# An S4D convolution with a LoRA FFN on one core: table setup in batches of 4, 8, 8 and 12 heads instead of 8, 16 and 8

## The diff under test

The batches are 4, 8, 8 and 12 heads. Ahead of the first K product the selection matmuls keep their place, but the lag-0 matmuls are gone: D is added when K is copied out of PSUM, by one engine (VectorE), and each group of four heads is stored by one DMA. The decay tables of both sides are grown by the same instructions. GpSimd takes part of the coefficient algebra and the first batch's coarse angles; VectorE takes the low parts of the weights (four instructions of 128x512), the masks and the first `u_lo`. Angles of the later batches move into steps 0, 3 and 4, their sines into steps 0 and 4 (heads 12 to 31 in step 4), their tables into steps 1, 5 and 6, and their K products into steps 2, 6 and 8. The Toeplitz block of head 0 is loaded in two parts and its first part is convolved first. The loop begins at step 10 instead of 6.

```diff
-BATCHES = ((0, 8), (8, 24), (24, H))
+BATCHES = ((0, 4), (4, 12), (12, 20), (20, H))
...
-        k_ps = [ffn_ps[:, 1, 0, 0:2 * P], pick_ps[:, 0:4 * P], pick_ps[:, 0:2 * P]]
+        first_k_ps = ffn_ps[:, 1, 0, 0:FINE]
+        k_ps = pick_ps[:, :].rearrange("p (g h b) -> p g h b", g=G, h=GH)
...
-        LOOP = (3, 15)
+        LOOP = (5, 15)
...
+            def store_k(n):
+
+                first, last = BATCHES[n]
+                sp.wait_ge(k_ready, n + 1)
+                for g in range(first // GH, last // GH):
+                    rows = kpad[g * GH:(g + 1) * GH, P:].rearrange("h (a b) -> h a b", b=FINE)
+                    sp.dma_start(rows, k_sb[:, g, :]).then_inc(k_stored[n], 16)
+
+            row = kpad[0:1, :]
+            store_k(0)
             sp.wait_ge(zeros_stored, 16)
-            for p in range(2):
-                sp.wait_ge(first_k_stored[p], 16)
-                load_t(p, p)
-            store_k(0, (2, 3))
+            sp.wait_ge(k_stored[0], 16)
+            sp.dma_start(t_raw[:, 0, 0:P], bass.AP(row.tensor, row.offset + 1, [[1, P], [1, P]])).then_inc(
+                first_block_loaded, 16)
+            sp.dma_start(t_raw[:, 0, P:], bass.AP(row.tensor, row.offset + 1 + P, [[1, P], [1, L - P]])).then_inc(
+                t_loaded[0], 16)
+            load_t(1, 1)
             for p in range(2):
                 load_x(p, p)
...
+                    store_k(max(1, (s - 3) // 2))
                 if here(s + 2, inner):
                     sp.wait_ge(u_lo_ready, s + 1)
                     load_u(s + 2, p)
                     sp.wait_ge(t_lo_ready, s + 1)
-                    if not inner and s in (0, 1):
-                        sp.wait_ge(first_k_stored[s + 2], 16)
                     if inner:
-                        for stored_k in k_stored:
-                            sp.wait_ge(stored_k, 16 * GH)
+                        for n, (first, last) in enumerate(BATCHES):
+                            sp.wait_ge(k_stored[n], 16 * (last - first) // GH)
+                    elif s + 2 in (4, 12):
+                        sp.wait_ge(k_stored[(s + 2) // 4 // 2 + 1], 32)
                     load_t(s + 2, p)
-                if not inner and 2 <= s < 6:
-                    store_k(s // 2, ((0, 1), (2, 3))[s % 2])
...
+            hs = slice(*BATCHES[0])
+            heads = BATCHES[0][1] - BATCHES[0][0]
+            pool.wait_ge(turn16_ready, 1)
+            P_.tensor_tensor(ang_c[:, hs], turn[:, 1, hs].rearrange("p (h o) -> p h o", o=1).broadcast_to([P, heads, COARSE]),
+                             coarse.rearrange("p (o n) -> p o n", o=1).broadcast_to([P, heads, COARSE]),
+                             ALU.mult).then_inc(pool_step, 1)
+            pool.wait_ge(pool_step, done + 1)
+            P_.tensor_scalar(ang_c[:, hs], ang_c[:, hs], const[:, C_OFF:C_OFF + 1], 1.0, ALU.add, ALU.mult).then_inc(pool_step, 1)
+            pool.wait_ge(pool_step, done + 2)
+            P_.tensor_scalar(sin_c[:, hs], ang_c[:, hs], MAGIC, 1.0, ALU.add, ALU.mult).then_inc(pool_step, 1)
+            pool.wait_ge(pool_step, done + 3)
+            P_.tensor_scalar(sin_c[:, hs], sin_c[:, hs], -MAGIC, 1.0, ALU.add, ALU.mult).then_inc(pool_step, 1)
+            pool.wait_ge(inv_a2_ready, 1)
+            P_.tensor_tensor(gain[:, :, :], gain[:, :, :],
+                             inv_a2[:, :].rearrange("p (a h) -> p a h", a=1).broadcast_to([P, 3, H]),
+                             ALU.mult).then_inc(gain_ready, 1)
+            pool.wait_ge(pool_step, done + 4)
+            P_.tensor_tensor(ang_c[:, hs], ang_c[:, hs], sin_c[:, hs], ALU.subtract).then_inc(ang_ready, 1)
             done += 4
-            pool.wait_ge(pool_step, done)
-            for j in range(J):
-                P_.tensor_scalar(mask[:, j], len_f[:, :], const[:, C_STEP + j:C_STEP + j + 1], None,
-                                 ALU.is_gt).then_inc(mask_ready, 1)
...
+            def decays(first, last, done):
                 hs = slice(first, last)
...
-                            grown.then_inc(ready, 1)
-                pool_steps[0] = done
-
-            pool_steps = [done]
+                for n in range(5):
+                    w = 1 << n
+                    sides = slice(0, 2) if n < 4 else slice(1, 2)
+                    count = sides.stop - sides.start
+                    base = decay[:, sides, hs] if n == 0 else pw[:, sides, n, hs]
+                    pool.wait_ge(pool_step, done)
+                    if n < 4 and first == 0:
+                        whole = decay[:, :, :] if n == 0 else pw[:, :, n]
+                        P_.tensor_tensor(pw[:, :, n + 1], whole, whole, ALU.mult).then_inc(pool_step, 1)
+                        done += 1
+                    P_.tensor_tensor(
+                        amp[:, sides, hs, w:2 * w], amp[:, sides, hs, 0:w],
+                        base.rearrange("p a (h o) -> p a h o", o=1).broadcast_to([P, count, last - first, w]),
+                        ALU.mult).then_inc(amp_c_ready if n == 4 else pool_step, 1)
+                    done += n < 4
+                return done
+
             pool.wait_ge(decay_ready, 1)
-            decays(*BATCHES[0])
-            hs = slice(*BATCHES[0])
-            pool.wait_ge(sin_ready, 1)
-            pool.wait_ge(amp_c_ready, 1)
-            P_.tensor_tensor(amp_c[:, hs], amp_c[:, hs], sin_c[:, hs], ALU.mult).then_inc(table_ready, 1)
-            split_u(0, 0)
+            done = decays(*BATCHES[0], done)
+            pool.wait_ge(u_lo_ready, 1)
             split_u(1, 1)
-
-            pool.wait_ge(w_hi_ready, 2)
-            P_.tensor_tensor(w_lo[:, :, 0:L], w_raw[:, :, :], w_hi[:, :, 0:L].bitcast(f32), ALU.subtract).then_inc(w_ready, 1)
-            decays(*BATCHES[1])
+            done = decays(*BATCHES[1], done)
             pool.wait_ge(t_lo_ready, 1)
             split_t(1, 1)
-            decays(*BATCHES[2])
...
-            steps(pool, split, 2, H)
+            split(2, 0, False)
+            split(3, 1, False)
+            split(4, 0, False)
+            done = decays(*BATCHES[2], done)
+            split(5, 1, False)
+            done = decays(*BATCHES[3], done)
+            steps(pool, split, 6, H)
...
-                first, last = (h // GH for h in BATCHES[n])
-                act.wait_ge(k_done, n + 1)
-                for h in channels:
-                    rows = slice(h * COARSE, (h + 1) * COARSE)
-                    own = k_ps[n][rows].rearrange("p (m x b) -> p m x b", x=2 * P // FINE, b=FINE)[:, :, h::3 * GH, :]
-                    to = k_sb[rows, first:last, :].rearrange("p (m r) b -> p m r b", r=2)
-                    A.activation(to, own, ACT.Copy).then_inc(k_ready_act, 1)
             sines(0)
+            for p in range(2):
+                split_u(p, p, 16)
+            act.wait_ge(w_loaded, 16)
+            for j in range(J):
+                A.activation(w_hi[:, j, 0:L], w_raw[:, j], ACT.Copy).then_inc(w_hi_ready, 1)
             act.wait_ge(picked, 2)
             A.activation(lora_b[0:3 * E * R, :], pick_ps[0:3 * E * R, :], ACT.Copy, scale=SCALING).then_inc(lora_b_hi, 1)
+            act.wait_ge(first_block_loaded, 16)
+            A.activation(t_hi[:, 0, 0:P], t_raw[:, 0, 0:P], ACT.Copy).then_inc(first_block_hi, 1)
+            act.wait_ge(t_loaded[0], 16)
+            A.activation(t_hi[:, 0, P:], t_raw[:, 0, P:], ACT.Copy).then_inc(t_hi_ready, 1)
+            split_t(1, 1, 16)
             A.activation(lora_b[LORA_K - 2:LORA_K, :], b_raw[LORA_K - 2:LORA_K, :], ACT.Copy).then_inc(lora_b_hi, 1)
             act.wait_ge(picked, 3)
             A.activation(w_hi[:, :, L:], pick_a_ps, ACT.Copy).then_inc(w_hi_ready, 1)
-            act.wait_ge(w_loaded, 16)
-            A.activation(w_hi[:, :, 0:L], w_raw[:, :, :], ACT.Copy).then_inc(w_hi_ready, 1)
...
-            sines(1)
-            sines(2)
...
-                if not inner and s in (2, 4):
-                    k_out(s // 2, (2, 3))
+                if not inner and s == 0:
+                    sines(1)
+                if not inner and s == 4:
+                    sines(2)
+                    sines(3)
...
+            V.scalar_tensor_tensor(turns16, turns, float(FINE), m, ALU.mult, ALU.subtract).then_inc(turn16_ready, 1)
...
+            t_n = did(V.tensor_tensor(cos_less_one, decay[:, 0], cos1[:, :], ALU.mult))
+            t_i = did(V.tensor_tensor(tmp[5][:, :], decay[:, 0], half[:, 1], ALU.mult))
             after(t_e)
...
+            dve.wait_ge(gain_ready, 1)
+            after(t_i)
+            t_p = did(V.tensor_tensor(prod[:, 1], gain[:, 1:3], pair(tmp[5]), ALU.mult))
...
+            t_n = did(V.tensor_tensor(tmp[6][:, :], cos_less_one, em1[:, :], ALU.add))
+            after(t_n)
+            t_n = did(V.tensor_tensor(prod[:, 0], gain[:, 0:2], pair(tmp[6]), ALU.mult))
+            after(t_n)
+            t_p = did(V.tensor_tensor(coef[:, :, :], prod[:, 0], prod[:, 1], ALU.add))
...
             def sides(n):
                 hs = slice(*BATCHES[n])
```

(225 more changed lines are left out.)

229 lines of the change are left out of this document (66 added, 163 removed).

## The program it belongs to

```python
# conditioning: H = 32 heads, N = 64 modes, L = 512, batch 128
dt = exp(log_dt); A = -exp(log_A_real) + 1j * A_imag; dtA = A * dt[:, None]
Cs = Cc * (exp(dtA) - 1.0) / A
K = 2.0 * einsum('hn,hnl->hl', Cs, exp(dtA[:, :, None] * arange(L))).real
u_m = u * mask                      # mask: position < length of the row
y = (causal convolution of u_m with K, by head) + u_m * D[:, None]
y = y * mask
# FFN on y, with 4 active experts of rank 8 and a softmax router
base = y @ W_base.T + b_base
z = einsum('bth,erh->bter', y, lora_A[active])
alpha = softmax(log(prior + 1e-12) + y @ router_W.T + router_b)   # the active ones
out = x + base + einsum('bteo,bte->bto', einsum('bter,eor->bteo', z, lora_B[active]) * 2.0, alpha)
```

## Where the time went without the edit

| | before |
|---|---|
| time, median of 3 runs | 216.98 us (216.01 to 217.26) |
| the profiled execution | span 211.8 us |
| busy: PE, PEld | 191.8 us (91%), 180.6 us (85%) |
| busy: VectorE, ScalarE, GpSimd | 130.7 us (62%), 98.8 us (47%), 105.0 us (50%) |
| 140 to 200 us, the loop | PE busy 60.0 us with 441 matmuls, 39 to a head: 5.3 us a head |
| 0 to 10 us | PE busy 2.98 us, VectorE 6.83 us |

### Profiler output for the unedited kernel

One profiled execution on the slowest core, in us unless ns is written; L12 is line 12 of the kernel. 1 busy time (PEld: TensorE's weight loads), 2 busy tenths in 40 slices (PEclk: granted clock), 3 DMA queues, 4 the chain that ended last, 5 costly groups with the idle time before them and its releaser, 6 DMA issues.

```text
span 211.8 us, 4437 instructions
## 1 busy us (share of the span) xinstructions
PE 191.8 (91%) x1303; PEld 180.6 (85%) x1303; DVE 130.7 (62%) x363; ACT 98.8 (47%) x278; POOL 105.0 (50%) x118
## 2 busy tenths in 40 slices
PE   0688709979999999999999999999999999999992
PEld 0465609979999999999999999999999999999991
DVE  4999996866465555546556655556555555555653
ACT  2552233544454555555555555555555555555331
POOL 3789958804444444444444444444444444544000
PEclk9999955999999999999999999999999999999999
DMA  3900804306737565565565565565666665566332
GB/s 99 336 34 10 239 4 149 102 0 199 197 111 243 164 212 183 196 206 185 202 194 197 203 197 194 193 199 199 200 192 195 193 204 196 194 198 211 99 110 99
DMA packets 20788, 35.67 MB, mean 168 GB/s; under 512 B 3574, under 2 KB 3990, under 8 KB 20652
## 3 DMA queue, kind: packets, MB, share of 16 engines
q1 hardware_dynamic: 20780, 35.58, 52.6%
HBM read 27.10 MB, written 8.47 MB: 168 GB/s over the span
## 4 chain that ended last, share of the span: by engine, by line
PE 77%; DVE 17%; issue 1%; ACT 1%; DMA 1%; DVEq 0%
PE ffn_ps L841 44%; PE conv_ps L827 26%; PE ffn_ps L856 4%; DVE ang_c L581 3%; PE zt_ps L851 2%; DVE sin_f L670 1%; DVE amp_f L672 1%; DVE amp_c L666 1%; DMA modes<-modes_in 1%; DVE o_sb L729 1%; DVE ang_c L584 1%; DVE ang_f L602 1%; DVE c L758 1%; DVE ang_c L590 1%; ACT c_hi L472 1%
## 5 line engine op out<-in xcount | busy, mean ns | idle before, releaser
L331 POOL TENSOR_TENSOR u_lo<-u_raw,u_hi 128x512 fp32r<-128x512 f32 x32 | 41.4, 1295 | 80.2 <-ACT u_hi L398 80.2
L841 PE MATMUL ffn_ps<-w_hi,c_hi 128*128 128x292 f32 (+1 forms) x256 | 78.7, 307 | 0.2 <-DVE o_sb L729 0.2
L841 PE MATMUL ffn_ps<-w_hi,c_lo 128*128 128x292 f32 (+1 forms) x256 | 74.2, 290 | 0.0
L841 PE MATMUL ffn_ps<-w_lo,c_hi 128*128 128x292 f32 (+1 forms) x256 | 73.9, 289 | 0.0
L841 PEld LDWEIGHTS ffn_ps<-w_hi,c_hi 128*128 128x128 f32 x256 | 48.6, 190 | 0.5 <-issue 0.3
L841 PEld LDWEIGHTS ffn_ps<-w_lo,c_hi 128*128 128x128 f32 x256 | 48.7, 190 | 0.0
L841 PEld LDWEIGHTS ffn_ps<-w_hi,c_lo 128*128 128x128 f32 x256 | 48.5, 189 | 0.0
L335 POOL TENSOR_TENSOR t_lo<-t_raw,t_hi 128x512 fp32r<-128x512 f32 x31 | 40.4, 1303 | 4.2 <-DVE t_lo L717 2.0
L760 DVE TENSOR_TENSOR c_lo<-c,c_hi 128x512 fp32r<-128x512 f32 x32 | 22.2, 692 | 27.6 <-ACT c_hi L472 27.6
L827 PE MATMUL conv_ps<-u_hi,t_lo 128*128 128x512 f32 (+3 forms) x128 | 27.1, 335 | 5.9 <-DVE t_lo L717 5.9
L402 ACT ACTIVATE t_hi<-t_raw 128x512 fp32r<-128x512 f32 x32 | 20.2, 630 | 19.5 <-DMA t_raw<-kpad 19.5
(11 more groups left out here) (144 smaller groups left out, 205.7 us busy)
## 6 DMA issues: line engine op xcount, KB each, us to landing
u_raw<-u_in SPq DMA_DIRECT2D x32, 256.0 KB, 3.1
t_raw<-kpad SPq DMA_DIRECT2D x32, 256.0 KB, 3.7
x_sb<-x_in SPq DMA_DIRECT2D x32, 256.0 KB, 3.1
out<-o_sb SPq DMA_DIRECT2D x32, 256.0 KB, 2.0
w_raw<-wt_in SPq DMA_DIRECT2D x1, 1024.0 KB, 7.3
la<-la_in SPq DMA_DIRECT2D x1, 256.0 KB
lb<-lb_in SPq DMA_DIRECT2D x1, 256.0 KB
const<-const_in SPq DMA_DIRECT2D x1, 160.5 KB, 2.4
```

Of the source, the lines that this page charges most:

```text
L331: P_.tensor_tensor(u_lo[:, p], u_raw[:, p], u_hi[:, p].bitcast(f32), ALU.subtract).then_inc(u_lo_ready, 1)
L841: mm = nc.tensor.matmul(ffn_ps[:, p, bank, 0:cols.stop - cols.start], cc[:, p, j * P:(j + 1) * P], w[:, j, cols], start=(n == 0 and j == 0 ...
```

## A guess before measuring

TensorE, full from about 37 us, was taken as the bound: 216.98 us less 10.6 of setup and clock gains plus 7 of added stalls gives 213.4 us, range 208.5 to 218; chances 0.73 faster, 0.12 same, 0.15 slower.

## Measured

Change in run time: +11.4%.

The changed kernel takes 241.8 us (median; 240.9 to 244.6), against 216.8 us for the kernel before on the same chip: 1.114 times as long (95% interval 1.109 to 1.120), 25 us slower. The forecast was 213.4 us. The profile after is that of the slowest of the four executions, which the ratio leaves out, and the two profiled spans differ by 30.7 us where the medians differ by 25.0: the traces are read for where the time goes, the times for how much.

The account below looks back on a forecast made before the run.

Parts of the forecast that it names:

- the first K product: Setup: 4 heads, half the decay instructions on GpSimd and a shorter coefficient chain start it at 14.8 instead of 16.89 us.
- the first Toeplitz load: Setup: the first load of a Toeplitz block comes at 17.5 instead of 19.81 us.
- the wait of 5.93 us for the low part of head 0's block: Setup: TensorE waits behind VectorE's angles of heads 8 to 31; the new order puts the low part right after its load.
- The first FFN: End of setup: starts at about 26.5 instead of 36.09 us, 9.6 us gained.
- The 1 us more for the slow FFN matmuls: TensorE from 32 to 37.5 us, at granted clock 0.50: its FFN matmuls at full clock gain 1 us more.
- one dependence for the stores: Head 4's K, stored only in step 2, must be read back before its convolution: 3 us more.
- The angles, sines and tables inside the pipeline: Steps 3 to 7: some 12 us of angles, tables and copies, plus step 4's sines, cost TensorE 4 us.
- The slack of 0.5 us a step: Pipeline steps: VectorE's round takes 4.8 us a head with waits, TensorE's 5.3, leaving VectorE 0.5 us to spare.
- The strongest case against: Stalls at head 4 and steps 5 to 7 reach 5 us, dropping the clock; two slow stretches cost 2.75 each: about 219.5 us.

## Looking back

### Why the prediction was wrong

**The main cause.** The change puts the K stores of steps 2, 7 and 9 where others must wait behind them. SyncE issues its DMAs in order, and a store waits for VectorE's last work of its step, so in steps 7 and 9 the next loads of u and of the Toeplitz block go out late. ScalarE works in program order too: it stands at those loads with the exponential of another head behind it, and TensorE then stood 3.99 and 5.87 us at the transpose of z, the experts' values that the exponential scales. With only these two stores moved behind the loads, the changed kernel fell from 1.114 to 1.069 times the time before, by 9.9 us. The kernel before, with nothing but its own stores moved ahead of its loads, rose to 1.051 times, by 11.0 us. Both directions show the same cause. In step 2 the same wait was 5.98 us, but what held the exponential last was head 4's block, whose K had just been stored. With head 4's load of u also ahead of the store, and its splits last on ScalarE, the kernel fell to 1.050 times, by another 4.0 us. There ScalarE's order is what freed the exponential, as the block was split at 48.86 us, against 49.40 without these edits.

**What was right.** The setup was forecast well in its first part: the first K product at 14.8 us, measured 14.91; the first Toeplitz load at 17.5 us, measured 18.03; the wait of 5.93 us for the low part of head 0's block did go. The first FFN was forecast for 26.5 us and came at 29.17. Most of the difference is on VectorE: the preparation of `lora_b` and of the weights' last columns ran there from 25.11 to 26.92 us, and only then could VectorE mask head 0's convolution, whose last matmul had ended at 24.93. So the gain was 6.9 us, not 9.6. The 1 us more for the slow FFN matmuls was too high as well: before, they ran at the half clock from 36.09 to about 37.4 us, which at full clock gives back 0.7 us.

**The step that failed.** The prediction counted one dependence for the stores, that head 4's K must be stored and read back before its convolution, at 3 us. It took the convolution for the one that waits and did not follow what stands behind the wait. The splits of head 4 stood ahead of head 1's exponential on ScalarE, and TensorE waited 5.98 us for that head's z. The stores of steps 7 and 9 did not occur in the prediction at all, though nothing in those steps needs the K they store, and the diff shows them above the loads. In place of its 3 us the stores and head 4's order cost 13.9 us. The read-back itself was the small part: with head 4's splits last on ScalarE, its convolution waited 1.02 us for the block with the tables in place, and 2.18 us with the late tables left out.

**A term of the right kind, too small.** The angles, sines and tables inside the pipeline were put at 4 us. Left out, they gave back 7.8 us with the stores in place and 8.4 us (1.050 to 1.012) with the stores cured. Three things made them dearer. The prediction put them at some 12 us of VectorE in steps 3 to 7, and they held VectorE for 15.4 us there (4.6, 2.7, 3.4, 3.9 and 0.8 us); within the first of these blocks an angle multiplication took 1.49 us beside GpSimd's work, and 0.42 us alone. TensorE's waits of 2.21 and 2.02 us for the residual additions behind these blocks in steps 5 and 6 were each followed by about 3.4 us of work at half clock. The slack of 0.5 us a step was no measure either: it came from one distance of 4.8 us between two such additions, waits included, while in the loop VectorE is busy for 34.0 of 60 us. And ScalarE did the sines of step 4 between two table loads before it came back to the exponential, as the timeline after shows:

```profile
61.07 0.62 ACT L501 ACTIVATE c_hi<-c 128x512 fp32r<-128x512 f32 x1
61.71 1.28 ACT L446 ACT_TABLE_LOAD   x1
63.01 0.42 ACT L446 ACTIVATE sin_f<-ang_f 128x256 f32<-128x256 f32 x1
63.33 0.40 ACT L448 ACTIVATE sin_c<-ang_c 128x256 f32<-128x256 f32 x1
64.69 0.52 ACT L446 ACTIVATE sin_f<-ang_f 128x384 f32<-128x384 f32 x1 [0.96 <-DVE ang_f L586]
65.16 0.52 ACT L448 ACTIVATE sin_c<-ang_c 128x384 f32<-128x384 f32 x1
...
66.74 1.28 ACT L478 ACT_TABLE_LOAD   x1
```

TensorE waited 1.79 us for z behind that. The Trainium skill, in "ScalarE: Activation LUTs", section "What ACT_TABLE_LOAD costs", gives 1,283 ns for a load, and the trace agrees (1.28 us); it gives 2.66 us for a whole switch, with a drain, and here the sine began 1.32 us after the end of the instruction ahead of the load (61.69 to 63.01), so no drain of that size is seen.

**The strongest case against.** It named stalls of 5 us that drop the clock, with two slow stretches, and 219.5 us. Two stalls of 5 us and two stretches of 2.75 us would by its own terms be 216.98 - 10.6 + 10 + 5.5 = 221.9 us. The mechanism was there, but more often than twice. After the first long wait the windows of the timeline after show it (us, PE busy, PEld, DVE, ACT, POOL, granted clock, DMA, GB/s):

```profile
46.00:48.00 2.00, 0.00 (x0) 0.00 (x0) 0.00 (x0) 0.63 (x1) 0.54 (x1) 1.00 0.82 144
48.00:50.00 2.00, 0.00 (x0) 0.00 (x0) 0.00 (x0) 0.60 (x2) 0.73 (x1) 0.60 0.98 330
50.00:52.00 2.00, 0.48 (x3) 0.52 (x4) 1.33 (x4) 0.68 (x6) 1.74 (x4) 0.50 0.55 211
52.00:54.00 2.00, 2.00 (x11) 2.00 (x11) 1.21 (x4) 1.80 (x4) 1.84 (x4) 0.50 0.00 0
54.00:56.00 2.00, 2.00 (x11) 1.86 (x10) 2.00 (x2) 0.00 (x0) 2.00 (x2) 0.69 0.00 0
56.00:58.00 2.00, 1.00 (x8) 0.80 (x6) 2.00 (x6) 0.00 (x0) 1.76 (x5) 1.00 0.00 0
```

TensorE stopped at 45.5 us, the granted clock fell to 0.50 (1.2 GHz) after about 3 us of rest, and it stayed there until about 55 us, 3.5 us into the new work. The profile has five such stretches, about 49 to 55, 76 to 79, 86 to 89, 97 to 103 and 117 to 123 us. TensorE worked through about 22 us of them (3.6, 3.4, 3.4, 5.4 and 6.1), and half of that, an estimate of 11 us, is what the lower clock costs; it answers to the 10.9 us by which TensorE's busy time behind the first FFN grew for the same matmuls. Three of the stretches lie behind the long waits at the transpose of z and two behind the waits in steps 5 and 6. So each of these waits was paid for twice, in the wait and in the clock. No run held the clock up with everything else unchanged, so its share is read from the traces and not isolated.

**What stays open.** With the stores and head 4 cured and the late tables left out, the kernel still took 1.012 times the time before, though its FFNs began 7.2 us earlier. From there on its trace has 9.0 us more idle time of TensorE than before (14.3 against 5.3) and 2.5 us more busy time. Waits of 2.18, 2.05 and 3.01 us were left, at head 4's block and at the transpose of z behind the stores of steps 2 and 9. That they are the rest of the loss was read from the timeline and not tested.

### What to carry to other kernels

When a DMA is moved in a queue, ask what stands behind it and how long it will wait there itself, and not only who needs its data: a store that waits for the last work of a step belongs behind the loads of the next ones. Follow a late load through every engine that works in program order, since it holds back work that has nothing to do with it; here late loads delayed another head's softmax. Where the data cannot come earlier, as head 4's block, it is the waiting engine's order that can be changed. A gain in the setup is kept only if the work that it postponed fits into the slack of the pipeline, and VectorE's slack is to be counted with the durations that it has beside a busy GpSimd.

### What the runs showed of the hardware that was not expected

The same instruction of VectorE in the changed kernel, a multiplication of 128x256 values, took 0.42 us when GpSimd was idle and 1.49 us when GpSimd's 128x512 subtraction began 0.11 us ahead of it:

```profile
29.14 0.42 DVE L565 TENSOR_TENSOR ang_c<-turn,const 128x256 f32<-128x256 f32 x1
```

```profile
53.83 1.49 DVE L565 TENSOR_TENSOR ang_c<-turn,const 128x256 f32<-128x256 f32 x1
```

```profile
53.72 1.32 POOL L376 TENSOR_TENSOR u_lo<-u_raw,u_hi 128x512 fp32r<-128x512 f32 x1
```

The granted clock also fell after waits of only 2.2 and 2.0 us (ended at 75.52 and 85.00 us), after which it was 0.50 from 76 to 79 and from 86 to 89 us. After the waits of 1.88 us (ended at 58.88 us), 1.48 us (65.87) and 1.79 us (69.50) it stayed at 1.00.
